# Reordering Gram units, a z split and one set of loads in an embedding tower's blocks

**Profiler page.** The page is one execution under the profiler, slowest core; times in us unless marked ns, Lnnn a source line. Parts: engine busy times, 40 slices in busy tenths (PEclk is TensorE's granted clock), DMA queues, the critical chain, the costliest instruction groups (busy, mean ns, idle before and its releaser), DMA issues.

```text
span 393.9 us, 14062 instructions
## 1 busy us (share of the span) xinstructions
PE 335.2 (85%) x6290; PEld 316.2 (80%) x6290; DVE 202.5 (51%) x467; ACT 157.9 (40%) x266; POOL 277.1 (70%) x274
## 2 busy tenths in 40 slices
PE   0768887679899999999999999997999999863686
PEld 0758777569799988999898989897999889743676
DVE  3688569447534764477445854475447644200211
ACT  2361444223363445433452345343534355421514
POOL 6887778777777777777777777777777777771200
PEclk9998999859899999999999999999999999975689
DMA  6995344453322533254322642253325311341400
GB/s 165 248 236 123 94 117 144 146 186 93 94 69 69 195 87 102 66 177 99 110 68 91 180 110 57 68 197 99 90 70 180 93 53 55 130 139 31 157 18 1
DMA packets 33925, 44.35 MB, mean 113 GB/s; under 512 B 19051, under 2 KB 25832, under 8 KB 33866
## 3 DMA queue, kind: packets, MB, share of 16 engines
q1 hardware_dynamic: 24834, 26.04, 22.5%
q0 software_dynamic: 8512, 17.31, 16.3%
q10 hardware_dynamic: 520, 0.12, 0.1%
HBM read 32.94 MB, written 10.49 MB: 110 GB/s over the span
## 4 chain that ended last, share of the span: by engine, by line
POOL 57%; issue 19%; PE 11%; DVE 5%; DMA 5%; ACT 2%; ACTq 1%; SPq 1%
POOL emb L387 57%; PE p_pick L447 5%; DMA work<-in_tbl 4%; DVE onehot L789 2%; DVE parts L795 2%; PE p_mlp L468 2%; PE p_gram L462 1%; ACTq L253 1%; PE p_turn L489 1%; PE p_pick L468 1%; DMA emb<-in_tbl,idx 1%; ACT parts L609 1%; PE p_mlp L505 1%; PE p_gram L468 1%; PE p_turn L423 0%
## 5 line engine op out<-in xcount | busy, mean ns | idle before, releaser
L387 POOL DMA_INDIRECT emb<-in_tbl,idx x262 | 273.8, 1045 | 80.7 <-issue 79.0
L789 DVE TENSOR_SCALAR onehot<-ids_wide,row_no 125x512 fp32r<-125x512 uint16 (+1 forms) x382 | 162.8, 478 | 66.8 <-PE p_pick L447 61.1
L447 PE MATMUL p_pick<-onehot,parts 125*128 125x256 f32 x1248 | 165.7, 290 | 28.6 <-DVE parts L795 17.6
L447 PEld LDWEIGHTS p_pick<-onehot,parts 125*128 125x128 f32 x1248 | 155.8, 197 | 31.8 <-issue 17.0
L618 ACT ACTIVATE emb_t<-p_pick 128x512 f32<-128x512 f32 (+1 forms) x46 | 40.1, 873 | 85.6 <-PE p_pick L447 85.6
L462 PE MATMUL p_gram<-emb_t 128*27 128x27 f32 x4096 | 57.4, 198 | 11.0 <-issue 5.3
L462 PEld LDWEIGHTS p_gram<-emb_t 128*27 128x27 f32 x4096 | 47.6, 109 | 22.3 <-issue 13.6
L624 ACT ACTIVATE emb_t<-p_turn 128x512 f32<-128x512 f32 x64 | 46.1, 726 | 40.5 <-PE p_turn L423 40.5
L423 PE MATMUL p_turn<-ident,emb 128*128 128x128 f32 x256 | 40.6, 284 | 6.9 <-DMA emb<-in_tbl,idx 6.4
L643 ACT ACTIVATE work<-p_gram 128x432 f32<-128x432 f32 x32 | 17.0, 532 | 53.8 <-PE p_gram L462 51.1
L812 DVE TENSOR_TENSOR hid_parts<-work,hid_parts 128x256 fp32r<-128x256 f32 x32 | 13.6, 425 | 46.4 <-ACT hid_parts L667 46.4
(11 more groups left out here) (38 smaller groups left out, 86.9 us busy)
## 6 DMA issues: line engine op xcount, KB each, us to landing
gram_dram<-work SPq DMA_DIRECT2D x8, 864.0 KB
ids_wide<-in_ids_p SPq DMA_DIRECT2D x39, 128.0 KB, 3.3
work<-in_tbl SPq DMA_DIRECT2D x9, 480.0 KB
emb<-in_tbl,idx POOLq DMA_INDIRECT x262, 3.0
gram_dram<-work SPq DMA_DIRECT2D x8, 416.0 KB
work<-gram_dram SPq DMA_DIRECT2D x88, 29.2 KB
emb<-in_tbl SPq DMA_DIRECT2D x2, 480.0 KB
work<-in_w_pairs SPq DMA_DIRECT2D x3, 234.0 KB
```

The costliest lines, as they stand in the source:

```text
L387: pool.indirect_dma_start(emb[:, h, slot], None, tables[f], bass.IndirectOffsetOnAxis(idx[:, b, h, at:at + 1], 0),).then_inc(landed, 16)
L447: last = pe.matmul(p_pick[w % 2][:, cols], rows, onehot[:, hot, cols], start=c == 0 and part == 0 and n == tables_of(w)[0], stop=c == CHUN ...
L789: dve.tensor_scalar(onehot[:, made % ONEHOTS, 0:width(w)], ids_wide[0:ROWS, w, 0:width(w)], row_no[0:ROWS, number:number + 1], None, ALU.i ...
```

**Starting point.**

- time, median of three runs: 398.38 us
- profiled execution, its own time: 395.85 us
- its span: 393.9 us
- TensorE busy: 335.2 us (85%)
- GpSimd busy: 277.1 us (70%), of it the 262 gathers 273.8 us, 1045 ns each
- VectorE busy: 202.5 us (51%)
- ScalarE busy: 157.9 us (40%)
- granted TensorE clock, 147 to 311 us: 1.00
- the same, 356.15 us to the end: 0.77
- gathers (line 387) on the chain that ended last: 57% of the span

**Reference program.**

```python
e = jnp.stack([tbl_0[ids[:, 0]], ..., tbl_26[ids[:, 26]]], axis=1)   # (2048, 27, 128)
z = jnp.einsum('bfd,bgd->bfg', e, e)[:, TRIL_I, TRIL_J]              # (2048, 351)
h = jnp.concatenate([z, dense_ctx], axis=1)                          # (2048, 367)
h = jnp.maximum(h @ W_top1 + b_top1, 0.0)                            # 512
h = jnp.maximum(h @ W_top2 + b_top2, 0.0)                            # 256
y = h @ W_top3                                                       # 1
```

**Change tried.** In the steps of blocks 1 to 6, TensorE's first Gram unit moves behind the transpose of group 1 of the second half, the second behind layer 1, the third ahead of layer 2, and the fourth ahead of the sixth bank; ScalarE's copies follow the same order, with the high part of z ahead of the first Gram copy. VectorE makes all of the fourth bank's one-hot columns and then the low part of z. The third z chunk of block 6 is loaded by ScalarE's queue in the last step, not by SyncE's; the last step's order on TensorE stays.

```diff
--- before.py
+++ after.py
@@ -302,7 +302,8 @@
                 for c in range(ZCHUNKS):
                     if c == 1:
                         sp.wait_ge(wrap_stored, (b + 1) * 16)
-                    load_pairs(sp, b % 2, c, z_in[c])
+                    if not (b == LAST - 1 and c == ZCHUNKS - 1):
+                        load_pairs(sp, b % 2, c, z_in[c])
                     if DROWS[c]:
                         load_dense(b, c)
 
@@ -542,23 +543,23 @@
                 pick(b + 1, 1, late)
                 pick(b + 1, 2)
                 turn(b, 1, 0)
-                grams(b, 0)
                 pick(b + 1, 3, early)
                 turn(b, 1, 1)
+                grams(b, 0)
                 pick(b + 1, 3, late)
-                grams(b, 1)
                 layer1(b - 1, range(0, 2))
                 turn(b, 1, 2)
                 layer1(b - 1, range(2, N1))
+                grams(b, 1)
                 pick(b + 1, 4, early)
                 turn(b, 1, 3)
                 pick(b + 1, 4, late)
+                grams(b, 2)
                 layer2(b - 1)
-                grams(b, 2)
+                grams(b, 3)
                 pick(b + 1, 5, ahead)
                 layer3(b - 1)
                 pick(b + 1, 5, rest)
-                grams(b, 3)
 
             def last_step():
                 for g in range(GROUPS):
@@ -724,29 +725,33 @@
                 copy_picked(b + 1, 1)
                 copy_picked(b + 1, 2)
                 copy_turned(b, 1, 0)
-                copy_gram(b, 0)
                 high_of_z(b - 1)
                 copy_turned(b, 1, 1)
+                copy_gram(b, 0)
                 copy_picked(b + 1, 3)
-                copy_gram(b, 1)
                 layer1_out(b - 1, 0)
                 layer1_out(b - 1, 1)
                 copy_turned(b, 1, 2)
                 layer1_out(b - 1, 2)
                 layer1_out(b - 1, 3)
+                copy_gram(b, 1)
                 copy_turned(b, 1, 3)
                 copy_picked(b + 1, 4)
+                copy_gram(b, 2)
                 layer2_out(b - 1, 0)
                 layer2_out(b - 1, 1)
-                copy_gram(b, 2)
+                copy_gram(b, 3)
                 copy_picked(b + 1, 5)
-                copy_gram(b, 3)
 
             def last_step():
                 for g in range(GROUPS):
                     copy_turned(LAST, 0, g)
                 copy_gram(LAST, 0)
                 copy_turned(LAST, 1, 0)
+                act.wait_ge(z_split, (LAST - 1) * ZCHUNKS)
+                act.wait_ge(gram_stored, LAST * 16)
+                act.wait_ge(wrap_stored, LAST * 16)
+                load_pairs(act, (LAST - 1) % 2, 2, z_in[2])
                 copy_turned(LAST, 1, 1)
                 copy_gram(LAST, 1)
                 copy_turned(LAST, 1, 2)
@@ -849,9 +854,8 @@
             def step(b):
                 for w in range(3):
                     make(b + 1, w, all_of[w])
-                make(b + 1, 3, early)
+                make(b + 1, 3, all_of[3])
                 low_of_z(b - 1)
-                make(b + 1, 3, late)
                 make(b + 1, 4, early)
                 low_of_hid1(b - 1)
                 make(b + 1, 4, late)
```

**Predicted.** The prediction took GpSimd's gathers to set the end, TensorE's savings to be worth 0 there, and 1 us to be gained in the tail: 398.4 - 1 = 397.4 us, range 395.0 to 400.3.

**Outcome.** Run time went down by 0.5%.

The changed kernel took 394.85 us, the kernel before 397.81 us (medians of 19 runs each, measured together). The ratio is 0.995, with a 95% interval of 0.9925 to 0.9974: about 2 us faster (the medians alone differ by 3.0 us), clear of noise and under 1%. One of the 19 runs of the changed kernel took 461.67 us at a granted clock of 0.655; it is left out of the ratio.

A forecast was written before the change was run, and what follows sets the result against it.

The forecast's parts named there:

- What bounds the kernel: Whole run: GpSimd's gathers, held back only by their own issue, set the end; TensorE, though busy in the middle blocks, doesn't.
- What TensorE saves: Blocks 1 to 6: first Gram unit, moved behind the z loads, saves about 1.5 us a block, some 9 us over six.
- All of this is worth 0 at the end: At the end: TensorE's savings, the earlier Gram store and the z split gain 0 us; TensorE gives its savings back in waiting.
- The issue gap in the tail: Last Gram unit, after 357.79 us: its 2.02 us issue loss may go with earlier z loads; 0 to 2 us, taken 1.
- ScalarE's four issues: The z loads ScalarE now issues cost it about as much as SyncE's 3.25 us, in a stretch where it waits.
- The strongest way to slower: Tail: TensorE, 9 us ahead, idles longer and gets a lower clock, adding 3 to 4 us, 402 us; slower given 0.10.

**Why the prediction was right in its outcome and short by a term.**

**The main cause.** The kernel is faster by about 2 us, in all likelihood because its stream of gathers is shorter by as much, and that because the columns of zeros and ones that VectorE makes (one-hots) hold the gathers up less in the new order. With the order of the work alone changed, and no load moved, the kernel took 394.75 us, as fast as the whole change. From the 39th gather to the last the stream takes 296.1 and 296.2 us in two traces of the old order and 294.2, 294.3 and 294.6 us in three traces of the new one. Issue gaps are the same, so it is the gathers' own time that shrinks. That one-hots do this to gathers is shown: a gather takes 0.94 us beside an idle VectorE; of the seven that started beside 32 one-hots put back to back, six took 1.24 to 1.28 us and one 2.87 us, the stream grew by 3.8 us against the changed kernel's, about half of what the time grew by, and the kernel took 1.6% longer than the one before. With nearly all one-hot work left out, the stream took 280.7 us in the old order and 281.7 us in the new one, so that the order's advantage on it was gone. That the stream's 2 us are the 2 us of the time is argued from their size. The profiled executions as a whole overlap (395.85 and 396.24 us in the old order, 394.68 to 396.88 us in the new one), since the stretch after the last gather alone varies from 38.1 to 40.1 us in them. Nor does the stream explain all: with transposes made twice the kernel took 392.5 us with a stream of 294.6 us.

**What bounds the kernel: right.** The prediction held that GpSimd's gathers set the end and TensorE doesn't. After the change the last transpose again waits for its gather, 3.87 us. Making transposes twice until TensorE's lead was gone again cost nothing (392.5 us), which speaks against TensorE's lead as the cause. The slack was thin, though: with only the z chunk moved and the old order kept, the last transpose waited 0.21 us, and where the gathers ended 14 us sooner, with one-hots cut to 8 samples, TensorE in the old order set the end. That it sets it in some runs of the kernel before as well is possible, and was not shown.

**What TensorE saves: right in sum, less so in parts.** Forecast were 1.5 us a block and some 9 us over six from the first Gram unit of each, moved behind the z loads; TensorE reached the last block 9.9 us earlier. The first Gram units gave 5.8 us of that (17.0 to 11.2 us), not 9: they came down to 1.8 to 2.0 us and not to the 1.59 us reckoned with, and in block 1 there was nothing to save, with 1.83 us before and 1.85 us after. Less waiting for one-hots (10.8 to 7.8 us) gave 3 us more. That the sum came out at 9.9 us is partly luck: with only the z chunk moved, which changes nothing up to there, TensorE reached the last block 3 us later than in the kernel before. As forecast, the lead was spent on waiting for gathers, 15.9 instead of 6.4 us.

**"All of this is worth 0 at the end": the step that failed.** The prediction took the stream of gathers as fixed, since it waited for nobody. It waits for nobody in the sense of semaphores, but its instructions get longer beside another engine's. A new order of TensorE's work moves the one-hots against the gathers, and the stream became 1.9 us shorter instead of staying as it was. Of it 1.3 us lie in the last 31 gathers, beside which 14 one-hots are made instead of 22, and which take 38.8 us instead of 40.2 us. With transposes made twice there were 18 one-hots beside them, and they took 39.3 us. The one-hots that moved to earlier gathers did not make those slower: 255.4 us instead of 256.0 us for 192 gathers. Why not was not isolated; nor was why the kernel with transposes made twice is faster still than the whole change, by 2 us.

**The issue gap in the tail: wrong.** The prediction gave 0 to 2 us, taking 1, for a gap ahead of the last Gram unit that was to go with the z loads, which it placed shortly before. It is 2.02 us before, 1.92 us after, 1.80 us with the loads moved alone. Even before the change it opens at 361.5 us, 5 us after the last of these loads is issued; after the change it is 12 us, and the gap is as long. So they are not what makes it, and what does stays open. This term of 1 us was worth 0.1 us, the term of 0 was worth 2 us, and that the sum of 1 us came out near the 2 us measured is luck. The predicted 397.4 us were above the measured 394.85 us by 2.6 us, of which 0.6 us is the kernel before, measured at 398.38 us first and at 397.81 us later; 394.85 us itself lies just below the 395.0 us at which the stated range begins.

**ScalarE's four issues: right in this kernel.** The prediction let the four z loads that ScalarE now issues cost nothing, since it waits there. They take 3.90 us, and its next copy starts 0.05 us after them, when the transposes that it copies are just done. It is not so wherever TensorE is not waiting for gathers: with one-hots cut to 8 samples ScalarE's copy came late behind these issues, and the last transpose waited 2.00 us for it.

**The strongest way to slower: it was half there.** It was that TensorE, ahead by 9 us, would idle longer and run the tail at a lower clock, for 3 to 4 us. TensorE did idle longer ahead of the end, and the granted clock from the 231st gather to the last fell from 0.93 to 0.76. But right after the last gather the clock was at 0.50, the 1.2 GHz level, before the change too. Windows of 12 us from the last gather on, the kernel before and then the changed one:

```profile
355.21:367.21 12.00, 4.54 (x260) 3.89 (x260) 1.10 (x3) 2.69 (x6) 0.94 (x1) 0.50 0.14 45
367.21:379.21 12.00, 9.66 (x66) 9.24 (x66) 1.70 (x4) 4.84 (x12) 2.42 (x4) 0.87 0.36 120
```

```profile
354.25:366.25 12.00, 4.70 (x261) 4.05 (x261) 1.10 (x3) 2.69 (x6) 0.94 (x1) 0.50 0.12 41
366.25:378.25 12.00, 9.96 (x68) 9.55 (x68) 1.70 (x4) 5.40 (x13) 2.42 (x4) 0.86 0.35 115
```

The number behind the five busy times is the clock. The second stretch of each is alike too, 0.87 and 0.86, and layer 1's 36 matmuls took 6.15 us instead of 5.90 us.

**What to carry to other kernels.**

An engine that waits for no semaphore is not thereby of fixed length: compare the mean duration of its instructions beside a busy and beside an idle neighbour, here 1.07 to 1.11 against 0.94 to 0.95 us. Where GpSimd issues the gathers that bound a kernel, VectorE's work is part of that bound, and cutting the one-hots to 8 samples, which a right kernel can't do, moved the time more (8 us in the old order, 13 us in the new) than the new order did (2 us). A lead won on an engine with slack shows its worth, here most of 7 us, only once the bound is lifted; the two changes belong together. And a difference of 2 us in 395 is not to be read from one profile of each kernel, whose other parts vary by as much.

**What the runs showed of the hardware.**

- A gather's instruction of 128 rows takes 0.94 us on GpSimd and 0.30 us of issue, 1.25 us from one to the next; beside 32 one-hots of 0.40 us each back to back it takes 1.24 to 1.28 us, and once 2.87 us. The Trainium skill's page "SBUF — State Buffer", section "Who interferes with whom", says that the instruction that comes second is blocked for the whole of the other; the 0.34 us by which a gather mostly grows here is less than one one-hot's 0.40 us, and the 1.93 us of the one gather is nearly five of them.
- In the six middle blocks a Gram unit of 128 small matmuls took 1.5 to 2.0 us with no loads of z issued beside it (once 2.60 us, with an issue gap of 0.88 us), and 2.5 to 3.4 us in the five blocks of the kernel before in which they were. With loads from two queues at a time, in the last block, one took 6.2 us, with issue gaps of 0.15 to 0.56 us. That these gaps are instructions arriving late is a guess; no run here separates it.
- The profiled execution can be an outlier of its own kernel: 396.88 us where five others took 391.98 to 393.11 us, and 395.56 us where the others took 401.31 us or more. The stream of gathers, compared trace by trace over two and three profiles, gave a steadier difference than the spans did.
